# Four chained graph layers on one core: a row scale broadcast through DRAM instead of TensorE, and TensorE's float32 products gathered into groups

## The chip, the cores and the metric

The kernel runs on 1 of the 8 cores of a Trainium2 chip. The core has five engines with a queue of instructions each: TensorE (PE, products and transpositions into the eight PSUM banks), VectorE (DVE), ScalarE (ACT), GpSimd (POOL) and SyncE (SP, which here only issues DMAs). They meet at semaphores. The metric is the device time of one launch in microseconds.

## The reference, cut to what matters

There are 128 graphs of 128 nodes with 128 features. Four layers follow each other, each on the normalised and rectified result of the one before. Only the last one touches the changed product, so it is given whole, and the others in outline.

```python
h = relu(layernorm(x));  x = x + L0(h, adj)   # two convolutions, exp(-distance) * adj @ message, GRU
h = relu(layernorm(x));  x = x + L1(h, adj)   # adj @ (h @ theta) and h @ W_h, mixed by a gate, ELU
h = relu(layernorm(x));  x = x + L2(h, adj)   # h + relu(adj @ layernorm(h) @ W_rel + layernorm(h) @ W_root)
h = relu(layernorm(x));  x = x + L3(h, adj)

def L3(h, adj):
    agg = epsilon * h + einsum("bnm,bmd->bnd", adj, h)
    u = agg @ W1 + b1                                      # 512 hidden features
    u = u * rsqrt(mean(u * u, axis=-1) + 1e-6) * rms_weight
    return silu(u) @ W2 + b2
```

## The kernel before, in words

**Groups and stages.** The 128 graphs are taken four at a time, in 32 groups; nearly every tile is 128 x 4 x 128 float32. The work on a group is cut into six stages, N, A1, A2 (layer 0), B1 (layer 1), B2 (layer 2) and C (layer 3). In turn t the engines work on stage N of group t, A1 of group t-1, and so on up to C of group t-5: six groups are under way, and there are 37 turns. Stage C exists in turns 5 to 36 and A2 in turns 2 to 33, so turns 5 to 33 are full ones.

**What sets the order.** Each engine's instructions of a turn are written out by hand in one fixed sequence, `turn(t)` in each engine's block, with a semaphore wait ahead of each step. No engine overtakes in its own queue: a late step holds everything behind it.

**Two kinds of TensorE work.** Products that need float32 accuracy but have a wide moving operand are split: both operands are held as a rounded part (`_hi`) and a remainder (`_lo`) of type float32r, and three matmuls give hi·hi, hi·lo and lo·hi (`parts_product`, L384 to L386, with `split_product` and `two_products` around it). The other kind are full float32 products, four small ones of 128 columns for the four graphs (`per_graph`, L372), which the trace shows as 8 matmul records, and transpositions (`turned`, L378).

**Stage A2 on TensorE.** The second convolution has 17 taps. `odd_conv_taps` makes 8 steps of three matmuls, `even_conv_taps` 9 and `pair_conv_taps` 9. The same stage makes the distances (`left`, `right`, into bank 7), and after them the product of messages and masked affinities (`nmp`).

**Stage C, the scale.** `agg` is the product of `h3` and `adj_eps` in bank 1. ACT rounds it to `agg_hi` (L776) and copies it (L778), DVE makes `agg_lo` (L1028), and TensorE multiplies with the Gram matrix of W1 and with W1 itself (four hidden chunks, drained by ACT at L797 to L809). DVE turns the Gram product into `square` (L1044), whose sum over features is the sum of squares of the hidden row; TensorE makes that sum (L592), DVE adds a constant (`mean_square`, L1101), and POOL takes the power -1/2 (`rms_scale`, L1333). `rms_scale` has one number for each node on the partition of the node, but the hidden tiles have features on partitions and nodes along the row. So TensorE multiplies the column, repeated 128 times, with the identity: `rms_wide`, every node's scale along the row of every partition, in bank 0, and ACT copies it out (L855). DVE multiplies the four chunks with it (L1161, L1176), ACT takes tanh, DVE finishes the SiLU (L1172, L1178, L1196), and four `per_graph` calls multiply with W2 in bank 5.

**ACT's order around the distances** is: `odd_conv` (L731), row sums of the adjacency (L738), exp of the distances (L744), `h0_hi` and `h0` (L751, L752, from the transposition of `h0n`), `h3` of stage C (L759, four instructions), `h2` of stage B2 (L769, four), `agg_hi` and `agg` (L776, L778).

## Time and profile before

| | |
|---|---|
| Median of 3 runs | 1296.66 us (1295.83 to 1296.98) |
| The profiled execution | 1296.33 us |
| Its span in the trace | 1294.5 us |
| PE busy | 1226.0 us (95%) |
| DVE busy | 1145.1 us (88%) |
| ACT busy | 843.0 us (65%) |
| POOL busy | 616.4 us (48%) |
| DMA | 38.29 MB, mean 30 GB/s |

The profile is of one execution and has times in us unless ns is written. The busy share is an average over the whole span. The chain of waits is followed back from the last instruction. The view of who waited for whom sums the idle time of an engine just before an instruction by what released it. The timeline lists instructions in order of time, repeats merged. A matmul's duration in it includes the time in which the next one already runs, so the pace of TensorE is read from the distance between starts.

### The profile page before, as it was taken

The page shows a single profiled execution, that of the slowest core. Times are in us where ns is not written, and L with a number is a line of the kernel's source. Part 1 is how long each engine was busy: PE and PEld are TensorE (multiplying, and loading weights), DVE is VectorE, ACT ScalarE, POOL GpSimd, SP SyncE. Part 2 cuts the span into 40 slices and gives each one's busy share as a digit, 9 for nine tenths or more (in the row PEclk, how much of TensorE's full clock was granted, in tenths as well). Part 3 has the DMA queues.
Part 4 walks back from the last instruction along what each step waited for, and adds up shares of the span by engine and source line. Part 5 has one row for each costly group of instructions (what it writes and reads, how often), then busy time and mean ns, then how long its engine had stood idle before and what let it go on. Part 6 is the DMA issues. An engine that isn't in the chain of part 4 may idle for free.

```text
span 1294.5 us, 26946 instructions
## 1 busy us (share of the span) xinstructions
PE 1226.0 (95%) x8668; PEld 1129.9 (87%) x8668; DVE 1145.1 (88%) x3106; ACT 843.0 (65%) x1734; POOL 616.4 (48%) x686
## 2 busy tenths in 40 slices
PE   2999999999999999999999999999999999999665
PEld 2988999999999999999999999999999999998555
DVE  6588999999999999999999999999999999988763
ACT  1556667677676766777667676766767767676442
POOL 4344445544544455455445545544555454444421
PEclk9999999999999999999999999999999999999877
DMA  4010001111100011111001111100011100000000
GB/s 150 1 50 25 9 26 34 34 34 34 34 16 19 34 33 34 34 34 34 9 26 34 34 34 34 34 10 26 34 34 34 33 34 26 4 23 17 9 9 17
DMA packets 19289, 38.29 MB, mean 30 GB/s; under 512 B 2256, under 2 KB 2256, under 8 KB 19024
## 3 DMA queue, kind: packets, MB, share of 16 engines
q1 hardware_dynamic: 19152, 36.57, 8.4%
q8 instruction: 73, 1.20, 0.4%
q14 instruction: 64, 0.52, 0.1%
HBM read 28.18 MB, written 8.39 MB: 28 GB/s over the span
## 4 chain that ended last, share of the span: by engine, by line
PE 83%; DVE 9%; issue 5%; ACT 1%; DMA 1%; POOL 0%; DVEq 0%; SPq 0%; POOLq 0%; ACTq 0%
PE bank L372 23%; PE bank L384 18%; PE bank L385 17%; PE bank L386 17%; PE bank L378 4%; PE bank L592 2%; DVE perceptron L1161 2%; PE bank L667 1%; DVE hom L1137 1%; DVE h0n L973 1%; DVE silu L1172 1%; DMA rows<-in_rows_dram 1%; DVE hom L1132 1%; DVE norm_stats L961 1%; DVE mix L1154 1%
## 5 line engine op out<-in xcount | busy, mean ns | idle before, releaser
L1358 POOL TENSOR_TENSOR h_less_n<-h,candidate 128x512 f32<-128x512 f32 x32 | 41.1, 1286 | 329.6 <-ACT candidate L918 329.6
L384 PE MATMUL bank<-c_hi,weights_hi 128*128 128x256 f32 (+1 forms) x544 | 163.6, 301 | 0.0
L386 PE MATMUL bank<-c_hi,weights_lo 128*128 128x256 f32 (+1 forms) x544 | 156.5, 288 | 0.0
L385 PE MATMUL bank<-c_lo,weights_hi 128*128 128x256 f32 (+1 forms) x544 | 156.1, 287 | 0.0
L372 PEld LDWEIGHTS bank<-weights,silu 128*128 128x128 f32 x1024 | 127.5, 200 | 24.8 <-DVE silu L1172 22.2
L372 PE MATMUL bank<-weights,silu 128*128 128x128 f32 x1024 | 133.8, 287 | 9.1 <-DVE silu L1172 7.7
L1275 POOL TENSOR_TENSOR norm_scale<-norm_scale,minus_half 128x4 f32<-128x4 f32 x128 | 133.9, 1046 | 10.7
L1333 POOL TENSOR_TENSOR rms_scale<-mean_square,minus_half 128x4 f32<-128x4 f32 x32 | 33.3, 1041 | 216.7 <-DVE mean_square L1101 216.7
L384 PEld LDWEIGHTS bank<-c_hi,weights_hi 128*128 128x128 f32 x544 | 103.7, 191 | 0.4 <-issue 0.3
L385 PEld LDWEIGHTS bank<-c_lo,weights_hi 128*128 128x128 f32 x544 | 103.2, 190 | 0.1
L386 PEld LDWEIGHTS bank<-c_hi,weights_lo 128*128 128x128 f32 x544 | 103.1, 190 | 0.0
L855 ACT ACTIVATE rms_wide<-bank 128x512 f32<-128x512 f32 x32 | 19.2, 599 | 98.9 <-PE bank L372 98.9
L961 DVE BATCH_NORM_STATS2 norm_stats<-x 128x6 f32<-128x128 f32 x384 | 82.3, 275 | 1.2
L384 PE MATMUL bank<-pair_hi,pairs_hi 128*128 128x256 f32 x256 | 80.3, 314 | 0.0
L385 PE MATMUL bank<-pair_lo,pairs_hi 128*128 128x256 f32 x256 | 73.4, 287 | 0.0
L372 PEld LDWEIGHTS bank<-weights,h 128*128 128x128 f32 x512 | 67.8, 193 | 6.3
L386 PE MATMUL bank<-pair_hi,pairs_lo 128*128 128x256 f32 x256 | 73.2, 286 | 0.0
L384 PE MATMUL bank<-h_hi,weights_hi 128*128 128x512 f32 (+1 forms) x160 | 70.7, 442 | 2.0 <-DVE h_lo L1021 2.0
L967 DVE BATCH_NORM_AGGREGATE norm_moments<-norm_stats 128x2 f32<-128x6 f32 x512 | 49.0, 157 | 22.9 <-DVE norm_stats L961 21.9
L372 PE MATMUL bank<-weights,h 128*128 128x128 f32 x512 | 68.3, 277 | 0.0
L1161 DVE TENSOR_TENSOR perceptron<-perceptron,rms_wide 128x512 f32<-128x512 f32 x96 | 61.8, 695 | 5.7 <-ACT rms_wide L855 5.7
L386 PE MATMUL bank<-h_hi,weights_lo 128*128 128x512 f32 (+1 forms) x160 | 63.6, 398 | 0.0
(225 smaller groups left out, 4344.0 us busy)
## 6 DMA issues: line engine op xcount, KB each, us to landing
x_in<-in_x_dram SPq DMA_DIRECT2D x32, 256.0 KB, 2.7
adj<-in_adj_dram SPq DMA_DIRECT2D x32, 256.0 KB, 3.0
adj_rows<-in_adj_rows_dram SPq DMA_DIRECT2D x32, 256.0 KB, 3.7
out_dram<-result SPq DMA_DIRECT2D x32, 256.0 KB, 2.0
perceptron<-in_split_dram SPq DMA_DIRECT2D x1, 1088.0 KB, 10.2
perceptron<-in_split_dram SPq DMA_DIRECT2D x1, 944.0 KB, 5.2
weights<-in_weights_dram SPq DMA_DIRECT2D x1, 640.0 KB, 6.3
rows<-in_rows_dram SPq DMA_DIRECT2D x1, 256.0 KB, 7.9
```

Of the source, the lines that this page charges most:

```text
L372: last = pe.matmul(out[:, b, :], lhs(b), rhs(b), start=start and b == 0, stop=stop, skip_group_check=True)
L378: last = pe.transpose(out[:, b, :], tile[:, b, :], identity[:, :])
L384: pe.matmul(out, a_hi, hi, start=start, stop=False, skip_group_check=True)
L385: pe.matmul(out, a_hi, lo, start=False, stop=False, skip_group_check=True)
L386: return pe.matmul(out, a_lo, hi, start=False, stop=stop, skip_group_check=True)
L592: last = pe.matmul(bank[1][:, 0, b:b + 1], square[:, b, :], ones[:, 0:1], start=True, stop=True, skip_group_check=True)
L961: last = dve.bn_stats(norm.stats[:, b, :], tile[:, b, :])
L967: last = dve.bn_aggr(norm.moments[:, b, :], norm.stats[:, b, :])
L1161: dve.tensor_tensor(hidden[c][:, :, :], hidden[c][:, :, :], rms_wide[:, :, :], ALU.mult).then_inc(scaled_ready[c], 1)
L1275: pool.tensor_tensor(norm.scale[:, :], norm.scale[:, :], minus_half[:, :], ALU.pow).then_inc(norm.scale_steps, 1)
L1333: pool.tensor_tensor(rms_scale[:, :], mean_square[:, :], minus_half[:, :], ALU.pow).then_inc(rms_scale_ready, 1)
L1358: pool.tensor_tensor(h_less_n[:, :, :], h0[g % 2][:, :, :], candidate[:, :, :], ALU.subtract).then_inc(h_less_n_ready, 1)
```

## The change

The product that made `rms_wide` and its copy on ACT are gone. SP now stores `rms_scale` to a small DRAM tensor (4 rows of 128, element by element, since a column has to become a row), waits for it to land, and loads the 2 KB back to all 128 partitions. The sum of squares moves up, directly behind the last hidden chunk, and writes to bank 7 instead of bank 1; `mean_square` moves up in DVE's order with it. On TensorE the steps are reordered so that transpositions and `per_graph` products stand next to each other more often. Nothing else of ACT's, DVE's or POOL's order changes.

```diff
@@ sync: turn(t)
                 if t.C.real:
+                    sp.wait_ge(rms_scale_ready, t.C.upto())
+                    if t.C.past(2): sp.wait_ge(rms_wide_loaded, t.C.transfers(1, 2))
+                    with nc.allow_non_contiguous_dma(reason="one column per graph becomes a row"):
+                        sp.dma_start(d_scale[t.C % 2, :, :].rearrange("b n -> n b"),
+                                     rms_scale[:, :]).then_inc(scale_stored, 16)
+                    sp.wait_ge(scale_stored, t.C.transfers(1))
+                    if t.C.past(1): sp.wait_ge(scaled_ready[CHUNKS - 1], t.C.upto(1))
+                    sp.dma_start(rms_wide[:, :, :], d_scale[t.C % 2, :, :].partition_broadcast(P)).then_inc(rms_wide_loaded, 16)
                     if t.C.past(0): sp.wait_ge(result_ready, t.C.upto())
@@ tensor: turn(t)
-                    even_conv_taps(range(0, 1))
+                    even_conv_taps(range(0, 9)).then_inc(even_conv_done, 1)
...
                     per_graph(bank[7], lambda b: left[:, b, :], lambda b: right[:, b, :]).then_inc(dist_done, 1)
-                    even_conv_taps(range(1, 6))
...
-                    even_conv_taps(range(6, 9)).then_inc(even_conv_done, 1)
-                    pair_conv_taps(range(0, 2))
+                    pair_conv_taps(range(0, 3))
...
                     split_product(bank[1][:, :, :], "W1", 3 * P, agg_hi[:, :, :], agg_lo[:, :, :]).then_inc(hidden_done[3], 1)
+
+                    pe.wait_ge(hidden_ready[1], g.upto())
+                    for b in range(PER):
+                        last = pe.matmul(bank[7][:, 0, b:b + 1], square[:, b, :], ones[:, 0:1],
+                                         start=True, stop=True, skip_group_check=True)
+                    last.then_inc(rms_done, 1)
...
-                    pe.wait_ge(square_ready, g.upto())
-                    pe.wait_ge(hidden_ready[3], g.upto())
-                    for b in range(PER):
-                        last = pe.matmul(bank[1][:, 0, b:b + 1], square[:, b, :], ones[:, 0:1],
-                                         start=True, stop=True, skip_group_check=True)
-                    last.then_inc(rms_done, 1)
...
-                    pe.wait_ge(rms_scale_ready, g.upto())
-                    per_graph(bank[0], lambda b: rms_scale[:, b:b + 1].to_broadcast([P, P]),
-                              lambda b: identity[:, :]).then_inc(rms_wide_done, 1)
@@ scalar: turn(t)
-                g = t.C
-                if g.real:
-                    act.wait_ge(rms_wide_done, g.upto())
-                    if g.past(1): act.wait_ge(scaled_ready[CHUNKS - 1], g.upto(1))
-                    act.activation(rms_wide[:, :, :], bank[0][:, :, :], ACT.Copy).then_inc(rms_wide_ready, 1)
@@ vector: turn(t), now behind normalise(norm2b, ...), before behind f_hom
+                    dve.wait_ge(rms_done, g.upto())
+                    if g.past(1): dve.wait_ge(rms_scale_ready, g.upto(1))
+                    dve.tensor_scalar(mean_square[:, :], bank[7][:, 0, 0:PER], square_bias[:, :], HID * RMS_EPS,
+                                      ALU.add, ALU.max).then_inc(mean_square_ready, 1)
...
-                        dve.wait_ge(rms_wide_ready, g.upto())
+                        dve.wait_ge(rms_wide_loaded, g.transfers(1))
@@ gpsimd: turn(t)
-                    if g.past(1): pool.wait_ge(rms_wide_done, g.upto(1))
+                    if g.past(1): pool.wait_ge(scale_stored, g.transfers(1, 1))
                     pool.tensor_tensor(rms_scale[:, :], mean_square[:, :], minus_half[:, :], ALU.pow).then_inc(rms_scale_ready, 1)
```

The next rows are TensorE's queue in a full turn, in the changed kernel with its own line numbers (its L380, L386 and L392 to L394 are the L372, L378 and L384 to L386 of before). First, where the distances (`right,left`) stand. Before, one even tap has been made by then:

```order
L386 MATMUL bank<-c_hi,weights_lo 128x256
L378 MATMUL bank<-identity,h0n 128x128 x4
L372 MATMUL bank<-right,left 128x128 x4
L384 MATMUL bank<-c_hi,weights_hi 128x256
L385 MATMUL bank<-c_lo,weights_hi 128x256
L386 MATMUL bank<-c_hi,weights_lo 128x256
```

And the same place now, where all nine even taps have been made:

```order
L394 MATMUL bank<-c_hi,weights_lo 128x256
L386 MATMUL bank<-identity,h0n 128x128 x4
L380 MATMUL bank<-right,left 128x128 x4
L386 MATMUL bank<-identity,gru 128x128 x4
L392 MATMUL bank<-pair_hi,weights_hi 128x256
L393 MATMUL bank<-pair_lo,weights_hi 128x256
L394 MATMUL bank<-pair_hi,weights_lo 128x256
```

The transposition of `h0n` and the distances moved behind eight more even taps; only the transposition of `gru` and three pair taps are left between the distances and `agg`. Second, TensorE's queue from `agg` (`adj_eps,h`) to the Gram product (`agg_hi,gram_hi`), before:

```order
L372 MATMUL bank<-adj_eps,h 128x128 x4
L384 MATMUL bank<-pair_hi,pairs_hi 128x256
L385 MATMUL bank<-pair_lo,pairs_hi 128x256
L386 MATMUL bank<-pair_hi,pairs_lo 128x256
L372 MATMUL bank<-masked,message 128x128 x4
L384 MATMUL bank<-h_hi,weights_hi 128x512
L385 MATMUL bank<-h_lo,weights_hi 128x512
L386 MATMUL bank<-h_hi,weights_lo 128x512
L384 MATMUL bank<-agg_hi,gram_hi 128x512
```

And now:

```order
L380 MATMUL bank<-adj_eps,h 128x128 x4
L380 MATMUL bank<-masked,message 128x128 x4
L380 MATMUL bank<-weights,h_1 128x128 x4
L392 MATMUL bank<-h_hi,weights_hi 128x512
L393 MATMUL bank<-h_lo,weights_hi 128x512
L394 MATMUL bank<-h_hi,weights_lo 128x512
L392 MATMUL bank<-agg_hi,gram_hi 128x512
```

The message product (`weights,h_1`) came in from behind the hidden chunks, and one pair tap left. Third, the end of a turn on TensorE, up to the first odd tap (`128x4x66`) of the next turn, before:

```order
L667 MATMUL bank<-rel,adj 128x128 x4
L384 MATMUL bank<-nmp_hi,weights_hi 128x512
L385 MATMUL bank<-nmp_lo,weights_hi 128x512
L386 MATMUL bank<-nmp_hi,weights_lo 128x512
L372 MATMUL bank<-weights,silu 128x128 x4
L384 MATMUL bank<-x_conv_hi,weights_hi 128x512
L385 MATMUL bank<-x_conv_lo,weights_hi 128x512
L386 MATMUL bank<-x_conv_hi,weights_lo 128x512
L384 MATMUL bank<-x_conv_hi,weights_hi 128x512
L385 MATMUL bank<-x_conv_lo,weights_hi 128x512
L386 MATMUL bank<-x_conv_hi,weights_lo 128x512
L372 MATMUL bank<-weights,silu 128x128 x12
```

And now:

```order
L392 MATMUL bank<-x_conv_hi,weights_hi 128x512
L393 MATMUL bank<-x_conv_lo,weights_hi 128x512
L394 MATMUL bank<-x_conv_hi,weights_lo 128x512
L676 MATMUL bank<-rel,adj 128x128 x4
L380 MATMUL bank<-weights,silu 128x128 x16
L392 MATMUL bank<-c_hi,weights_hi 128x4x66
```

The first of the four W2 products, which stood ahead of the last two `x_conv` products, now stands with the other three behind `rel,adj`.

## Rows read from the trace of the kernel before

**Rows 1.** Busy time, share of the span and instructions of each engine.

```profile
PE 1226.0 (95%) x8668; PEld 1129.9 (87%) x8668; DVE 1145.1 (88%) x3106; ACT 843.0 (65%) x1734; POOL 616.4 (48%) x686
```

**Rows 2.** Chain of waits, around turn 20: start us, us, what.

```profile
698.46 0.79 PE bank L592 x8
...
735.88 0.79 PE bank L592 x8
```

**Rows 3.** Who waited for whom: engine line, releaser: us in total, times, longest.

```profile
DVE agg_lo L1028 <- ACT perceptron L778: 34.9, 32, 4.8
...
PEld bank L372 <- DVE silu L1172: 22.2, 32, 3.4
```

**Rows 4.** Timeline of PE, one turn: start us, us, engine line op tiles count.

```profile
712.29 2.84 PE L372 MATMUL bank<-weights,silu 128*128 128x128 f32 x24
714.88 0.37 PE L384 MATMUL bank<-c_hi,weights_hi 128*128 128x264 f32 x1
715.09 0.29 PE L385 MATMUL bank<-c_lo,weights_hi 128*128 128x264 f32 x1
...
718.00 0.28 PE L384 MATMUL bank<-c_hi,weights_hi 128*128 128x256 f32 x1
...
718.36 0.60 PE L378 MATMUL bank<-identity,h0n 128*128 128x128 f32 x4
718.80 1.06 PE L372 MATMUL bank<-right,left 96*128 96x128 f32 x8
...
719.81 0.28 PE L385 MATMUL bank<-c_lo,weights_hi 128*128 128x256 f32 x1
...
723.79 1.05 PE L372 MATMUL bank<-adj_eps,h 128*128 128x128 f32 x8
```

**Rows 5.** Timeline of ACT, the same turn, from the exp of the distances.

```profile
719.89 0.60 ACT L744 ACTIVATE masked<-bank 128x512 f32<-128x512 f32 x1
...
721.34 1.65 ACT L759 ACTIVATE h<-x,norm_bias,norm_scale 128x128 f32<-128x128 f32 x4
722.88 1.65 ACT L769 ACTIVATE h<-x,norm_bias,norm_scale 128x128 f32<-128x128 f32 x4
...
724.88 0.60 ACT L776 ACTIVATE agg_hi<-bank 128x512 fp32r<-128x512 f32 x1 [0.35 <-PE bank L372]
```

**Rows 6.** Timeline of DVE, the same turn, with the idle time before and its releaser.

```profile
726.00 0.69 DVE L1028 TENSOR_TENSOR agg_lo<-bank,agg_hi 128x512 fp32r<-128x512 f32 x1 [0.87 <-ACT perceptron L778]
...
735.91 0.42 DVE L1095 TENSOR_TENSOR f_hom<-bank,deg_scale 128x256 f32<-128x256 f32 x1 [0.21 <-PE bank L386]
...
741.19 1.60 DVE L1142 SCALAR_TENSOR_TENSOR mix<-gate_tanh,hom 128x512 f32<-128x512 f32 x1
...
744.45 1.88 DVE L1161 TENSOR_TENSOR perceptron<-perceptron,rms_wide 128x512 f32<-128x512 f32 x3
...
750.27 0.68 DVE L1196 SCALAR_TENSOR_TENSOR silu<-silu,perceptron 128x512 f32<-128x512 f32 x1
```

**Rows 7.** Timeline of POOL, the same turn.

```profile
737.00 1.02 POOL L1333 TENSOR_TENSOR rms_scale<-mean_square,minus_half 128x4 f32<-128x4 f32 x1 [6.57 <-DVE mean_square L1101]
```

**Rows 8.** DMA issues: tiles, queue, count, KB each, median us from issue to landing.

```profile
x_in<-in_x_dram SPq DMA_DIRECT2D x32, 256.0 KB, 2.7
...
out_dram<-result SPq DMA_DIRECT2D x32, 256.0 KB, 2.0
...
rows<-in_rows_dram SPq DMA_DIRECT2D x1, 256.0 KB, 7.9
columns<-in_columns_dram SPq DMA_DIRECT2D x1, 13.0 KB, 1.6
```

**Rows 9.** Timeline of DVE in the last turn, at the scaling.

```profile
1283.06 1.90 DVE L1161 TENSOR_TENSOR perceptron<-perceptron,rms_wide 128x512 f32<-128x512 f32 x3 [2.96 <-ACT rms_wide L855]
```

**Rows 10.** Timeline of PE in turn 34, the first W2 product.

```profile
1231.22 5.47 PE L372 MATMUL bank<-weights,silu 128*128 128x128 f32 x32 [2.35 <-DVE silu L1172]
```

**Rows 11.** Stretches: us, busy of PE, PEld, DVE, ACT, POOL, granted clock, DMA share, GB/s.

```profile
1232.00:1234.00 2.00, 2.00 (x11) 2.00 (x11) 2.00 (x5) 0.72 (x1) 0.00 (x0) 0.50 0.00 0
```

More of the change, by code:

```diff
@@ L661, in turn @@
                     split_product(bank[5][:, :, :], "ih", 0 * P, x_conv_hi[:, :, :], x_conv_lo[:, :, :], start=False).then_inc(r_done, 1)
-                g = t.B2
-                if g.real:
-                    pe.wait_ge(rel_ready, g.upto())
-                    for b in range(PER):
-                        last = pe.matmul((bank[1], bank[6])[b // 2][:, b % 2 * 2 + 1, :], adj[g % 4][:, b, :], rel[:, b, :],
-                                         start=False, stop=True, skip_group_check=True)
-                    last.then_inc(conv_rel_done, 1)
                 g = t.A2
```

59 lines of the change are left out of this document (27 added, 32 removed).

## The prediction

> **What bounds the kernel now.** I read the busy shares first: PE 95%, DVE 88% [rows 1]. Two engines that full mean that PE's length alone may not tell the time. The chain of waits then gives the period of a full turn: the sum of squares (L592) starts at 698.46 and again at 735.88, so a turn takes 37.42 us [rows 2]. Next, who waits for whom: PE's weight loads wait 22.2 us in total for the first SiLU product, and DVE waits 34.9 us for ACT's copy of `agg` [rows 3], in nearly every turn. Those are the two joints of a loop that runs through both engines: DVE makes `agg_lo`, works down its queue to the SiLU products, PE takes these with W2, goes on into the next turn's convolution, distances and `agg`, ACT rounds `agg`, and DVE makes the next `agg_lo`. The timelines give its pieces. From the start of `agg_lo` (726.00) to the end of the last SiLU product (750.27 + 0.67 = 750.94) is 24.94 us of DVE with one idle gap of 0.21 [rows 6]. In this kernel the last SiLU product has a little slack and the first one has none; the loop is full all the same.
>
> **The removed product.** `rms_wide` is one `per_graph` call. Its price: the distances are the same kind of call, and from their start (718.80) to the second matmul behind them (719.81) is 1.01, of which 0.12 is the first one's column time (718.00 to 718.36 is three of them), so 0.89 us [rows 4]. PE also stops waiting at the first SiLU product. All of this is PE time.
>
> **The grouping.** Does a change of kind cost something that a group saves? Behind the three W2 calls, 712.29 to 715.09 is 2.80 us; less 0.13 for one odd matmul it is 2.67 = 3 x 0.89 [rows 4]. One call alone costs 0.89 as well. A cost of s per group would make these 3x + s and x + s, so s = 0. The bound below: the first split matmul behind a call starts 0.21 before its successor (714.88, 715.09) instead of 0.13, and six groups fewer a turn could be worth 6 x 0.08 = 0.5 us. I take 0, since the two sums agree.
>
> **The moved distances: the main term.** ACT's order is unchanged, and in it `h3` stands behind the exp of the distances and `h0`. The distances start at 718.80, exp at 719.89, `h3` at 721.34 and it ends at 722.99 [rows 4, 5]: 4.19 us from the start of the distances. Before, PE had the distances, eight even taps, the `gru` transposition and two pair taps to do in that time and came to `agg` at 723.79, later than needed. Now it has 0.89 (distances) + 0.44 (`gru`, the spacing of 718.36 to 718.80) + 3 taps x 0.36 = 2.41, and stands still for about 4.24 - 2.41 = 1.8 us in every full turn. ACT then has `h2` first: it is done with it 5.6 us after the start of the distances (722.88 + 1.54 - 718.80), after which `agg_hi` and `agg` take 724.88 to 726.00, 1.12 us [rows 5, 6]. So `agg_lo` starts 6.74 us after the distances.
>
> **The loop after.** Counted from the start of `agg_lo`:
> - DVE to the last SiLU product: 24.94 - 0.21 = 24.73. `mean_square` is moved inside this stretch and adds nothing.
> - All four W2 calls are now one group at the end, so the last one is followed by the taps: 0.05 + 0.89.
> - 24 odd matmuls 3.12 (714.88 to 718.00), nine even taps 9 x 0.36 = 3.27, the `h0n` transposition 0.44 [rows 4].
> - From the distances to `agg_lo`: 6.74.
>
> The sum is 39.24, against 37.42: +1.8 us a turn. This is the likeliest value. What could make it smaller is DVE's stretch. `rms_scale` runs at 737.00 before and about 4.4 us earlier after, since `mean_square` no longer waits behind `f_hom`; POOL's three sums behind it [rows 7] then lie beside other DVE work. DVE's operations on two SBUF tiles are slow beside POOL: `mix` takes 1.60 us where the SiLU product of the same shape takes 0.68 [rows 6], and two neighbours of `mix` are slowed likewise, by some 2 us in all. Moved earlier, POOL meets `h1_lo`, `c_lo` and `h_col_lo`, which are of that kind, and the products read from PSUM, which are not. I bound the gain by 0 and 1.2 us, and take 0. [...]
>
> Under that there is a floor from PE alone: it gives up 0.89 and at most 0.5 of waits and takes on 1.8 and a 0.1 to 0.3 wait for `square`, so a turn is not under 38.1 (+0.7). Above, +2.1: the 0.21 gap before `f_hom` stays and DVE meets POOL a little worse.
>
> The loop needs A2 and C together: 28 turn-to-turn steps from turn 5 to turn 33. 28 x 1.8 = 50.4.
>
> **The trip through DRAM.** The sum of squares now follows the last hidden chunk and is done about 5.3 us after the start of `agg_lo`; DVE reaches `mean_square` at 6.4, POOL is done with the power at 7.7. DVE needs `rms_wide` at 744.45 - 726.00 = 18.4 [rows 6]. That leaves 10.7 us for two DMAs with an issue each. Nothing in the trace writes 4-byte elements. Nearest rows: a store of 256 KB lands in 2.0, the small `columns` load in 1.6, a load of 256 KB in 2.7, and the one broadcast, `rows`, in 7.9 behind larger ones [rows 8]. The store has four times the pieces of `columns` (512 against 128), so between 1.6 and 6.4; the load between 2.7 and 7.9. I take 3 and 3, near the unqueued rows: landed about 7 us after the power, hidden by 3 to 4 us. At both upper ends (14.3) DVE would wait 4 us. SP's next waits, `result_ready` and the next `x_in`, come later than that in the turn, so they are not delayed.
>
> The Trainium skill, "DMA: Bandwidth & Descriptors", section "Specifications", says that under 512 B a DMA does a read-modify-write. It speaks against this store. By it the store would lie toward its upper end, 6.4; the sum would be the same, since 6.4 + 3 still fits in 10.7.
>
> In the last turns the cover is gone. In turn 36 DVE waits 2.96 us for `rms_wide` and scales at 1283.06 [rows 9]. There the power would end about 0.9 earlier, at 1280.3 (the sum of squares no longer waits for chunk 3), then 3 + 3 and two small gaps: 1286.5, +3.4 us. In turn 35 some 1 us more. Together +4.5, between +2 and +12.
>
> **The sum.** 1296.3 + 50.4 + 4.5 = 1351 us. The profiled execution took 1296.33 (span 1294.5 and 1.8 outside), 0.3 under the median of the runs, which makes no difference here. The likeliest case's own range is 1296 + 28 x 0.7 + 2 = 1318 to 1296 + 28 x 2.1 + 12 = 1367.
>
> **Rivals.**
> 1. *PE's own length sets the time, and the stall is filled (faster).* If the loop through DVE has slack that I don't see and `h3` is ready in time, a turn shrinks by 0.89 + 0.4: 1296 - 28 x 1.3 + 5 = 1265 us. For it: PE is 95% busy and the removed product is on its queue in every turn. Against it: the order of ACT puts `h3` behind the exp, and 4.24 against 2.41 us has no free variable. It decides from the point where the stall is under 1.3 us a turn. The half way, a stall of just that size, is no change. Chance 6%, and 3% for no change.
> 2. *The clock falls in the stall.* In turn 34 PE waits 2.35 us after several shorter gaps, and the next W2 calls take 5.47 instead of 4 x 0.89 = 3.6 us, with a granted clock of 0.50 (1.2 instead of 2.4 GHz) [rows 10, 11]. A 1.8 us stall each turn is near that, and a second shorter one before the last W2 call comes with it. For about 2 us lost each time, in half of the turns: 1351 + 28 = 1379; in all, 1407. Against it: before, no full turn has such a gap to judge by. The Trainium skill, "TensorE: Matmul & The Clock Gate", section "What's actually happening", says that throttled is the default state and activity releases it. Chance 13%.
> 3. *The trip through DRAM is late.* DVE stands before the scaling by 1 to 4 us each turn: 1351 + 28 x 2.5 = 1421. For it: 512 pieces of 4 bytes, and two round trips in series. Against it: 10.7 us of room. Chance 9%.
> 4. *The change does not do what it says:* grouping brings its 0.5 us a turn after all, but not in the loop's pieces. In the loop only the taps' neighbours count, so 1351 - 28 x 0.1 = 1348. It is inside the first case.
>
> **Chances.** The forecast's case 69%, rival 2 13%, rival 3 9%, rival 1 9% with its half way. Slower by over 0.2% (what a measurement here can tell from no change) 0.91, within 0.2% 0.03, faster 0.06. The range reaches from the low end of the first case to the half-turn case of rival 2: 1316 to 1385; it leaves out rival 1, most of rival 3 and the worse half of rival 2.
>
> **What would show each step.** In the timeline, PE idle of about 1.8 us before `agg`, released by ACT's `h3`; a period of 39.2 us between two sums of squares; PE waiting before the last W2 call for the last SiLU product; DVE's wait for ACT's copy of `agg` growing from 0.9 to about 3 us. DVE should not wait for the DMA before the scaling in full turns, and should by about 6 us in the last. The spacing of `per_graph` calls should stay 0.89 in a group. A granted clock under 1.0 in full turns is rival 2; a wait of DVE for `rms_wide` there is rival 3. No PE idle before `agg` would make the forecast wrong.

## The result, and the profile after

The changed kernel took 1493.2 us (median of 4 runs, 1489.5 to 1496.5), the kernel before, on the same chip, 1296.8 us (median of 4, 1295.8 to 1297.6). The ratio is 1.151, with a 95% interval of 1.149 to 1.154. The forecast was 1351 us with a range of 1316 to 1385. The direction was right, but the loss is 196 us instead of 54, and the time lies outside the range.

The page of the changed kernel, first busy time by engine, then the shares of the chain of waits:

```profile
PE 1252.8 (84%) x8412; PEld 1144.4 (77%) x8412; DVE 1114.3 (75%) x3106; ACT 821.6 (55%) x1702; POOL 623.7 (42%) x686
...
DMA 30%; PE 27%; DVE 14%; issue 12%; ACT 9%; POOL 6%; POOLq 0%; DVEq 0%; ACTq 0%; SPq 0%
DMA scale_dram<-rms_scale 20%; PE bank L380 10%; DMA rms_wide<-scale_dram 10%; PE bank L392 5%; PE bank L394 5%; PE bank L393 5%; ACT h L751 3%; DVE perceptron L1148 3%; ACT h L761 2%; POOL rms_scale L1320 2%; DVE silu L1159 2%; DVE norm2b_stats L948 2%; DVE agg_lo L1015 1%; POOL pair L1315 1%; ACT h L744 1%
```

PE was busy for 95% of the span [rows 1] and is now at 84%, with 256 matmuls fewer. Its busy time is nevertheless up by 27 us. The two transfers of the new trip make 30% of the chain. Who waits for whom (total us, times, longest):

```profile
DVE perceptron L1148 <- DMA rms_wide<-scale_dram: 150.4, 32, 14.6
PEld bank L380 <- DVE silu L1159: 119.2, 32, 17.5
...
DVE agg_lo L1015 <- ACT perceptron L770: 80.6, 32, 5.0
...
PE bank L380 <- ACT h L751: 52.6, 32, 3.1
```

The first of these did not exist before, and the last one only in three turns (7.6 us in all); the other two are the ones of [rows 3], grown from 22.2 and 34.9 us. Now one full turn along the chain (start us, us, what). It starts with `agg_lo`:

```profile
782.09 0.69 DVE agg_lo L1015
...
788.61 1.14 POOL rms_scale L1320
789.77 10.49 DMA scale_dram<-rms_scale
```

The load then begins at 800.27 (`rms_wide<-scale_dram` on SyncE's queue). The same turn on DVE (start us, us, operation, and in brackets the idle time before it with its releaser):

```profile
793.23 1.64 DVE L1100 TENSOR_TENSOR h_col_lo<-rel,h_col_hi 128x512 fp32r<-128x512 f32 x1
...
803.55 1.90 DVE L1148 TENSOR_TENSOR perceptron<-perceptron,rms_wide 128x512 f32<-128x512 f32 x3 [4.09 <-DMA rms_wide<-scale_dram]
...
809.37 0.68 DVE L1183 SCALAR_TENSOR_TENSOR silu<-silu,perceptron 128x512 f32<-128x512 f32 x1
...
825.22 0.69 DVE L1015 TENSOR_TENSOR agg_lo<-bank,agg_hi 128x512 fp32r<-128x512 f32 x1 [2.45 <-ACT perceptron L770]
```

And on PE:

```profile
806.43 5.47 PE L380 MATMUL bank<-weights,silu 128*128 128x128 f32 x32 [2.81 <-DVE silu L1159]
811.66 0.37 PE L392 MATMUL bank<-c_hi,weights_hi 128*128 128x264 f32 x1
...
818.51 1.06 PE L380 MATMUL bank<-right,left 96*128 96x128 f32 x8
822.75 1.16 PE L380 MATMUL bank<-adj_eps,h 128*128 128x128 f32 x8 [1.63 <-ACT h L751]
```

The stretch of the W2 products (us, busy of PE, PEld, DVE, ACT and POOL, granted clock, DMA share, GB/s):

```profile
804.00:808.00 4.00, 1.56 (x9) 1.57 (x10) 4.00 (x8) 3.42 (x6) 0.00 (x0) 0.86 0.02 4
808.00:812.00 4.00, 4.00 (x28) 4.00 (x28) 4.00 (x9) 3.07 (x6) 0.00 (x0) 0.71 0.00 0
812.00:816.00 4.00, 4.00 (x35) 4.00 (x34) 3.65 (x19) 1.64 (x7) 3.11 (x5) 1.00 0.00 0
```

Where the 196 us lie: POOL's first `rms_scale` starts at 146.1 (before: 138.1) and the last at 1463.9 (before: 1280.2). So 8 us come ahead of the first, 175.7 in the 31 steps between them, and 12.3 behind the last. Of the 175.7, the 28 steps from turn 5 to turn 33 have 152.0 (the power of turn 33 starts at 1345.2, before at 1185.1), and the last three have 23.7. A full turn takes 42.9 us: seven powers between 617.1 and 874.3, six turns. That is 5.4 us more than the 37.4 before.

### The profile page after: what moved, and what is told of

Read it like the earlier page. It is cut to its first block, busy times and chain, and to the rows that moved or that the text cites. A ratio compares the mean times of both kernels' runs of the same rounds, so it can differ in the third digit from the quotient of the medians.

```text
span 1490.5 us, 26401 instructions
## 1 busy us (share of the span) xinstructions
PE 1252.8 (84%) x8412; PEld 1144.4 (77%) x8412; DVE 1114.3 (75%) x3106; ACT 821.6 (55%) x1702; POOL 623.7 (42%) x686
## 4 chain that ended last, share of the span: by engine, by line
DMA 30%; PE 27%; DVE 14%; issue 12%; ACT 9%; POOL 6%; POOLq 0%; DVEq 0%; ACTq 0%; SPq 0%
DMA scale_dram<-rms_scale 20%; PE bank L380 10%; DMA rms_wide<-scale_dram 10%; PE bank L392 5%; PE bank L394 5%; PE bank L393 5%; ACT h L751 3%; DVE perceptron L1148 3%; ACT h L761 2%; POOL rms_scale L1320 2%; DVE silu L1159 2%; DVE norm2b_stats L948 2%; DVE agg_lo L1015 1%; POOL pair L1315 1%; ACT h L744 1%
## 5 line engine op out<-in xcount | busy, mean ns | idle before, releaser
L1345 POOL TENSOR_TENSOR h_less_n<-h,candidate 128x512 f32<-128x512 f32 x32 | 41.1, 1285 | 538.7 <-ACT candidate L905 538.7
L380 PE MATMUL bank<-weights,silu 128*128 128x128 f32 x1024 | 162.3, 330 | 121.5 <-DVE silu L1159 113.1
L380 PEld LDWEIGHTS bank<-weights,silu 128*128 128x128 f32 x1024 | 153.9, 240 | 129.9 <-DVE silu L1159 119.2
L1148 DVE TENSOR_TENSOR perceptron<-perceptron,rms_wide 128x512 f32<-128x512 f32 x96 | 60.6, 687 | 150.4 <-DMA rms_wide<-scale_dram 150.4
L392 PE MATMUL bank<-c_hi,weights_hi 128*128 128x256 f32 (+1 forms) x544 | 158.4, 291 | 2.3 <-DVE c_lo L1070 1.3
L394 PE MATMUL bank<-c_hi,weights_lo 128*128 128x256 f32 (+1 forms) x544 | 156.6, 288 | 0.0
L1262 POOL TENSOR_TENSOR norm_scale<-norm_scale,minus_half 128x4 f32<-128x4 f32 x128 | 133.4, 1042 | 10.7
L864 ACT ACTIVATE silu<-perceptron,half_rms 128x512 f32<-128x512 f32 x64 | 42.7, 714 | 143.6 <-DVE perceptron L1148 143.6
L392 PEld LDWEIGHTS bank<-c_hi,weights_hi 128*128 128x128 f32 x544 | 103.0, 189 | 3.3 <-issue 3.2
L394 PEld LDWEIGHTS bank<-c_hi,weights_lo 128*128 128x128 f32 x544 | 102.6, 189 | 0.0
L380 PE MATMUL bank<-adj_eps,h 128*128 128x128 f32 x256 | 39.8, 302 | 52.6 <-ACT h L751 52.6
L1015 DVE TENSOR_TENSOR agg_lo<-bank,agg_hi 128x512 fp32r<-128x512 f32 x32 | 22.1, 691 | 80.6 <-ACT perceptron L770 80.6
L380 PEld LDWEIGHTS bank<-adj_eps,h 128*128 128x128 f32 x256 | 33.4, 204 | 59.7 <-ACT h L751 59.7
L392 PE MATMUL bank<-pair_hi,pairs_hi 128*128 128x256 f32 x256 | 78.8, 308 | 0.0
L392 PE MATMUL bank<-h_hi,weights_hi 128*128 128x512 f32 (+1 forms) x160 | 71.7, 448 | 4.6 <-DVE gate_tanh L1113 4.6
L1290 POOL TENSOR_TENSOR masked<-masked,adj 128x512 f32<-128x512 f32 x32 | 41.0, 1280 | 80.3 <-ACT masked L736 80.3
L394 PE MATMUL bank<-pair_hi,pairs_lo 128*128 128x256 f32 x256 | 73.8, 288 | 0.0
L736 ACT ACTIVATE masked<-bank 128x512 f32<-128x512 f32 x32 | 19.1, 597 | 96.4 <-PE bank L380 96.4
```

Of the source, the lines that this page charges most:

```text
L380: last = pe.matmul(out[:, b, :], lhs(b), rhs(b), start=start and b == 0, stop=stop, skip_group_check=True)
L392: pe.matmul(out, a_hi, hi, start=start, stop=False, skip_group_check=True)
L394: return pe.matmul(out, a_lo, hi, start=False, stop=stop, skip_group_check=True)
L864: act.activation(silu[c][:, :, :], hidden[c][:, :, :], ACT.Tanh, scale=half_rms[:, c:c + 1]).then_inc(silu_tanh_ready[c], 1)
L1015: dve.tensor_tensor(agg_lo[:, :, :], bank[1][:, :, :], agg_hi[:, :, :].bitcast(F32), ALU.subtract).then_inc(agg_lo_ready, 1)
L1148: dve.tensor_tensor(hidden[c][:, :, :], hidden[c][:, :, :], rms_wide[:, :, :], ALU.mult).then_inc(scaled_ready[c], 1)
```

## The experiments

Twelve kernels were run, all beside the kernel before on the same chip. I name each by its label and give the length of a full turn as the distance between POOL's powers of `rms_scale` around 600 to 900 us.

### The change in two halves

`e1_group_only`: the new orders on PE and DVE, without the trip. The product and ACT's copy stay.

```diff
-  sp.dma_start(d_scale[...].rearrange("b n -> n b"), rms_scale)
-  sp.dma_start(rms_wide, d_scale[...].partition_broadcast(P))
+  per_graph(bank[0], rms_scale.to_broadcast, identity)   # PE, behind the first rel products
+  act.activation(rms_wide, bank[0], ACT.Copy)
```

> The changed kernel's order of TensorE, with rms_wide made by the product again (in its old place between the two pairs of rel/root products) and copied by ACT; no DMA for it. Theory A (the time is lost in two places: DVE waits for a DRAM trip of about 13.7 us where 9.7 us of room exist, and TensorE waits for h3 behind the moved distances): only the second is left, the loop is 38.3 to 39.2 us a turn, so 1296 + 28 x (0.9 to 1.8) = 1321 to 1347 us, with 1.6 us of TensorE idle before agg in each turn. Theory B (the new order of TensorE costs most, and DVE's wait for the DMA only takes the place of waits that it would have elsewhere): stays near the changed kernel, over 1430 us.

`e2_dram_only`: PE's order of before with the sum of squares moved forward, and the trip.

> TensorE's order of the kernel before, except that the sum of squares follows the last hidden chunk and rms_wide comes through DRAM as in the changed kernel. Theory A: DVE waits about 4 us before the scaling; from the start of agg_lo to the last SiLU product 28 us, then W2 0.9, then 11.1 us to the next agg_lo as before: 40.0 to 40.7 us a turn, 1296 + 28 x (2.6 to 3.3) + some 25 us in the last turns = 1394 to 1413 us. Theory B: 1270 to 1300 us, since TensorE is rid of 0.89 us a turn.

Measured: e1 1360.0 us, ratio 1.048 (1.045 to 1.051), turn 39.4 us. e2 1506.1 us, ratio 1.161 (1.157 to 1.165), turn 43.5 us. The two halves cost 63 and 209 us where the whole costs 196, so they don't add up. e1's timeline of PE has the stall of the forecast:

```profile
724.48 1.16 PE L372 MATMUL bank<-adj_eps,h 128*128 128x128 f32 x8 [1.63 <-ACT h L752]
```

e2 is slower than the whole change although it has no such stall. In before's order the first W2 product stands ahead of two `x_conv` products on PE's queue, and they wait behind it for the late SiLU:

```profile
760.03 2.08 PE L380 MATMUL bank<-weights,silu 128*128 128x128 f32 x8 [3.72 <-DVE silu L1162]
```

The stretch behind it, with the granted clock third from the end:

```profile
760.00:764.00 4.00, 3.97 (x16) 3.61 (x17) 4.00 (x8) 3.56 (x7) 0.00 (x0) 0.63 0.00 0
```

After 3.7 us of idle time one product takes 2.08 us instead of 0.9, at a granted clock of 0.63. Both expectations on e2 missed, theory A's by 90 us: I had priced the trip by what it adds to DVE alone. A part of e2's loss is not the trip's either. In e2 DVE's `h_lo` takes 1.63 us in the median, as in e5 below, which is before's order with the early sum alone and costs 28 us by itself. The trip in before's order so costs about 1506.1 - 1325.2 = 181 us.

### Who makes the store slow

`e3_store16`: the DRAM tensor is laid out by node, so the store has 128 pieces of 16 bytes. DVE then reads the wide scale with a stride.

```diff
-  sp.dma_start(d_scale[t.C % 2, :, :].rearrange("b n -> n b"), rms_scale[:, :])
+  sp.dma_start(d_scale[t.C % 2, :, :], rms_scale[:, :])
-  rms_wide = sb("rms_wide", [P, PER, P])
+  rms_nodes = sb("rms_nodes", [P, P, PER]); rms_wide = rms_nodes.rearrange("p n b -> p b n")
```

> The changed kernel, with the DRAM tensor laid out as (node, graph): the store has 128 pieces of 16 bytes instead of 512 of 4 bytes, the load is the same 2 KB to each partition, and DVE reads rms_wide with a stride of 16 bytes. If the number of pieces sets the store's time: it lands in 2 to 3 us, the trip is 6 to 8 us, DVE does not wait for it in full turns, and the kernel takes what the order alone costs plus the last turns, 1325 to 1355 us. If the write to DRAM and the read behind it are slow for any small store: DVE still waits 4 us a turn and the time stays within 1470 to 1500 us. If the strided read is slow on DVE: the four scalings take 1.2 us instead of 0.68, 2 us a turn, 1380 us.

Measured: 1386.0 us, ratio 1.068 (1.064 to 1.073). The transfers by issue (KB each, us to landing), then DVE's scaling among the groups (busy, mean ns, idle time before it):

```profile
rms_nodes<-scale_dram SPq DMA_DIRECT2D x32, 256.0 KB, 4.2
...
scale_dram<-rms_scale SPq DMA_DIRECT2D x32, 2.0 KB, 1.4
```

```profile
L1147 DVE TENSOR_TENSOR perceptron<-perceptron,rms_nodes 128x512 f32<-128x512 f32 x96 | 98.3, 1079 | 11.4 <-DMA rms_nodes<-scale_dram 11.4
```

The same 2 KB land in 1.4 us in the median (1.4 to 2.8) instead of 8.4 to 10.9, and DVE's wait for the trip falls from 150.4 us to 11.4. What it costs is the stride: 1079 ns a scaling instead of 687, so 1.6 us a turn for four. The third case of the expectation (1380 us) came closest. Of the loss, 107 us are gone.

`e9_store_one_graph`: is it the number of pieces? One graph's 128 values alone are stored and spread over all four.

```diff
-  sp.dma_start(d_scale[t.C % 2, :, :].rearrange("b n -> n b"), rms_scale[:, :])
+  sp.dma_start(d_scale[t.C % 2, 0:1, :].rearrange("b n -> n b"), rms_scale[:, 0:1])
-  sp.dma_start(rms_wide, d_scale[t.C % 2, :, :].partition_broadcast(P))
+  sp.dma_start(rms_wide, d_scale[t.C % 2, 0:1, :].to_broadcast([PER, P]).partition_broadcast(P))
```

> The changed kernel, but only one graph's scales are stored, in 128 pieces of 4 bytes instead of 512, and the load spreads this one graph's 128 values over all four graphs' places (the other three graphs are scaled by the first one's values). VectorE reads as in the changed kernel. Theory A (the store's 8.4 to 10.5 us go by its number of pieces): the store takes 1.4 to 3 us, VectorE no longer waits for the wide scale, and the kernel takes what the grouping without the trip takes, 1340 to 1370 us. Rival B (a store of 4-byte pieces, or the scattered side of it, is slow at any number): the store stays over 6 us and the kernel over 1430 us.

Measured: 1642.1 us, ratio 1.266. Theory A fell clearly. A quarter of the pieces still takes 7.2 to 9.8 us, and the load, now 512 reads of the same 512 bytes, went from 5.0 to 10.0:

```profile
769.83 7.19 DMA scale_dram<-rms_scale
777.03 10.19 DMA rms_wide<-scale_dram
```

That left two readings: 4-byte pieces are slow anywhere, or pieces that land side by side are. `e10_dma_probe` puts one extra store and one extra load a turn on SyncE's queue of a kernel with the product (e7, below), in six forms in turn:

```diff
+  store k: tight (b n), one graph tight, one graph 64 bytes apart, tight (n b), all 64 bytes apart, one graph 512 bytes apart
+  load k: 2 KB to all partitions, 4 x the same 512 bytes, 512 bytes once, 2 KB, 2 KB in 512-byte pieces, 128 different rows
```

> The grouping without the trip (as e7), and on SyncE's queue, each turn, one extra store of the scales to DRAM and one extra load, which nothing waits for but the queue itself. Six forms take turns, five or six times each. Stores: 512 pieces of 4 bytes side by side (as in the changed kernel), 128 of 4 bytes side by side (as e9), 128 of 4 bytes 64 bytes apart, 128 of 16 bytes side by side (as e3), 512 of 4 bytes 64 bytes apart, 128 of 4 bytes 512 bytes apart. Loads to all partitions: one 2 KB source (128 pieces of 2 KB), one 512-byte source read 512 times, one 512-byte source read 128 times, 2 KB again, one 2 KB source in 512 pieces of 512 bytes, and 128 different sources of 2 KB. Theory A (pieces that share a small stretch of DRAM are written one after another): the stores 64 and 512 bytes apart take 1.4 to 3 us, the ones side by side 7 to 10 us. Rival B (4-byte pieces are slow wherever they go): all the 4-byte stores take 7 to 10 us. Rival C (number of pieces): 128 pieces under 3 us, 512 over 7 us, which e9 already speaks against. For the loads, A makes one source read many times slow (512 reads of the same 512 bytes 10 us, 128 reads of 2 KB 5 us) and 128 different sources 2.7 us; if instead the number of pieces decides, both forms with 512 pieces take 10 us alike. The kernel itself stays at 1288 to 1300 us if such transfers cost the engines nothing.

Each store is timed from its issue to the issue of the load that waits for it. A store from SyncE's queue of 512 pieces of 4 bytes side by side:

```profile
822.06 0.38 SPq L365 DMA_DIRECT2D tight<-rms_scale  x1
831.23 0.33 SPq L375 DMA_DIRECT2D scratch<-tight  x1
```

And 128 pieces of 4 bytes, 64 bytes apart:

```profile
668.98 0.33 SPq L365 DMA_DIRECT2D one_by<-rms_scale  x1
670.38 0.33 SPq L375 DMA_DIRECT2D scratch<-one  x1
```

| store to DRAM | us, 5 or 6 times |
|---|---|
| 512 x 4 bytes, side by side | 8.8 to 11.4 |
| 128 x 4 bytes, side by side | 7.3 to 8.0 |
| 128 x 4 bytes, 64 or 512 bytes apart | 1.40 to 1.44 |
| 128 x 16 bytes, side by side | 1.4 to 2.1 |
| 512 x 4 bytes, 64 bytes apart | 2.5 to 3.1 |

| load to SBUF | us to landing |
|---|---|
| one 2 KB source, 128 pieces | 3.2 to 6.4 |
| the same 512 bytes, 512 times | 9.8 to 10.2 |
| the same 512 bytes, 128 times | 2.8 to 3.0 |
| one 2 KB source in 512 pieces | 3.1 to 3.3 |
| 128 different sources of 2 KB | 2.7 to 2.8 |

So a small size alone does not make the store slow (4 bytes apart: 1.4 us), nor does lying side by side alone (16 bytes: 1.4 to 2.1 us, in e3 up to 2.8), nor the number alone: 512 pieces spread out take less than half the time of 128 packed. What was slow each time is many small pieces in a short stretch of DRAM. Counted by 512 bytes, the two slow stores put 128 pieces into each, the 16-byte one 32, and the ones 64 bytes apart 8. In all forms the pieces came from 128 partitions, so whether that matters was not tried. For loads the number of readers of one short source matters likewise: 512 reads of 512 bytes take 10 us, 128 reads of them 3, and 512 reads spread over 2 KB 3 as well. The 2 KB load in 128 pieces took 5.0 to 6.4 us right behind the packed 4-byte store (once 3.2) and 3.8 to 4.2 behind the 16-byte one, so the store's form bears on the load behind it too. The Trainium skill, "DMA: Bandwidth & Descriptors", section "Specifications", says that under 512 bytes a DMA does a read-modify-write. This case does not contradict it, but it does not bear it out as a price for small pieces: 4 bytes took 1.4 us where they stood alone. That neighbours then rewrite a shared stretch one after another would fit both; no run here shows the mechanism.

### The moved distances, and the grouping by itself

`e4_group_h3first` gives ACT an order to match e1: `h3` and `h2` ahead of the exp of the distances and `h0`.

> As the run with the order alone (product instead of DRAM), and on ACT h3 and h2 are made ahead of the exp of the distances and of h0. Theory A: the TensorE idle before agg is gone and agg_hi no longer stands behind h2; the loop falls by 1.8 to 2.5 us a turn against the order alone, to 36.3 to 37.4 us: 1265 to 1298 us. If the idle before agg has another cause than ACT's order, the time stays at that of the order alone. If groups save 0.5 us a turn, it lies 10 us under the kernel before or more.

Measured: 1345.5 us, ratio 1.037. It missed. The stall ahead of `agg` is gone, but other waits grow, because POOL's `masked` and the powers behind it now wait for the later exp:

```profile
POOL masked L1296 <- ACT masked L756: 109.8, 32, 4.1
...
DVE x L1006 <- PE bank L378: 42.0, 32, 2.4
DVE h1n L966 <- POOL norm_scale L1268: 39.5, 29, 2.6
```

In e1 the first of these was 86.8 us and the second 37.3, and the third was not among the long ones. I read it so that the distances are needed early by two chains, and that ACT's order can serve only one of them; what each wait costs was not taken apart. `e7_group_conv_back` puts the taps back around the distances, in e1. `e8_after_conv_back` does it in the changed kernel.

```diff
-  even_conv_taps(range(0, 9)).then_inc(even_conv_done, 1)
+  even_conv_taps(range(0, 1))
   ... h0n, distances ...
+  even_conv_taps(range(1, 6))
   ... gru ...
+  even_conv_taps(range(6, 9)).then_inc(even_conv_done, 1)
-  pair_conv_taps(range(0, 3))
+  pair_conv_taps(range(0, 2))
   ... agg ...
+  pair_conv_taps(range(2, 3))
```

> The grouping without the trip (as e1), with the convolution taps, and so the distances, back where they stood before; messages, rel and the second layer's products stay grouped. Theory A (the 39.3 us a turn of e1 are the stall before the aggregation, which the late distances make through ScalarE's order; grouping itself is worth nothing): 37.3 to 37.8 us a turn, 1292 to 1312 us. Rival B (the other grouped pieces cost the time): over 38.8 us a turn, 1340 to 1360 us. If grouping gives something by itself (0.5 us a turn or more) it is under 1285 us.

> The changed kernel with the taps and distances back where they stood before, the trip through DRAM kept. Theory A (the turn is one loop: aggregation, rms_scale, trip, scaling, SiLU, second layer, next aggregation, and the stall before the aggregation lies in it): 1.2 to 1.8 us a turn less than the changed kernel's 43.1, so 1440 to 1462 us. Rival B (the trip's lateness already covers the distances, so the stall is no part of the loop): 1480 to 1500 us.

Measured: e7 1291.5 us (5 runs), ratio 0.995 (0.993 to 0.996), turn 37.1 us. e8 1435.3 us, ratio 1.107 (1.104 to 1.110), turn 41.1 us. Both speak for theory A, each just below the low end of its range. With e1 and the change they make a square:

| | distances early | distances late |
|---|---|---|
| product | 1291.5 (e7) | 1360.0 (e1) |
| trip | 1435.3 (e8) | 1493.2 (the change) |

Late distances cost 68 us with the product and 58 us with the trip; the trip costs 144 and 133.

`e5_before_early` is the kernel before with only the sum of squares moved forward. `e12_group_late_sum` is e7 with the sum of squares back in its old place, so only messages, rel and W2 products are grouped.

> The kernel before, with only the sum of squares (TensorE, now in bank 7 right behind the fourth first-layer product) and VectorE's mean_square moved forward; the wide scale is still a product. Theory A (early sum is free, product's place set nothing): 37.3 to 37.6 us a turn, 1290 to 1302 us. Rival B (the early sum makes the first-layer products or the embedding product in bank 7 wait on VectorE): 1 to 2 us a turn more, 1325 to 1355 us.

> Of the change only the grouping that moves no distances: messages ahead of the first layer, rel and the second layer behind the x_conv products; the product for the wide scale, the taps, the distances and the sum of squares as before. Theory A (each float32 product put beside another saves TensorE 0.08 us at the switch back to the split products; no other wait moves): 0.25 to 0.4 us a turn under the kernel before, 1284 to 1292 us. Rival B (the later second layer or messages make a new wait, or the switches cost nothing): 1295 us or more.

Measured: e5 1325.2 us, ratio 1.022 (1.019 to 1.025), turn 38.3 us, in rival B's range, though not by the waits in bank 7 that it named. e12 1286.4 us, ratio 0.991 (0.990 to 0.993), turn 37.0 us, in theory A's range, though not by its mechanism (see the grouping below): the quickest kernel of the study that computes everything, 10 us under the kernel before. What e5 pays for is on DVE, min/median/max ns around 600 to 900 us:

```profile
L1074 DVE TENSOR_TENSOR h_lo<-h,h_hi x7: 691/1636/1636, 634.2 to 864.0; 128x512 fp32r<-128x512 f32 x7
L1079 DVE TENSOR_TENSOR c_lo<-c,c_hi x7: 1776/1778/1778, 635.7 to 865.6; 128x512 fp32r<-128x512 f32 x7
```

And in the kernel e7, where `h_lo` starts a little ahead of POOL:

```profile
L1074 DVE TENSOR_TENSOR h_lo<-h,h_hi x8: 691/691/691, 620.3 to 880.0; 128x512 fp32r<-128x512 f32 x8
L1079 DVE TENSOR_TENSOR c_lo<-c,c_hi x8: 1776/1776/1776, 620.9 to 880.6; 128x512 fp32r<-128x512 f32 x8
```

With the power earlier, POOL's sums behind it run beside `h_lo` and `c_lo`, and these take 1.6 to 1.8 us instead of 0.67. `c_lo` is as slow in e7, so it has slack. What differs is `h_lo`, and PE's `hom_het` products, which need it, start late in e5. The Trainium skill, "SBUF — State Buffer", section "Who interferes with whom", says that a DVE instruction with two SBUF inputs contends with a POOL instruction that reads SBUF, and that the port they share is an exclusive lock. The rows agree: in e5 and e7 `h_lo` takes 0.69 or 1.64 us, and where it starts just ahead of POOL's `x_h`, as in the changed kernel, it is `x_h` that takes 2.10 us instead of 1.28. There are lengths between the two as well: `hom` and `x_conv_lo` take 1.09 and 1.22 us in the kernel before, beside POOL.

e10 pays the same price. Its `h_lo` took 1.75 us in the median, a turn 38.0 us, and the kernel 1320.6 us where e7 took 1291.5 and 1288 to 1300 were expected, although no engine's work waits for its transfers except POOL's next power, long after. I read this as a small shift that lets POOL come first; what shifts it was not tried and stays open.

### Both faults out

`e11_conv_back_store16` joins e8 and e3.

> The changed kernel with the taps and distances back where they stood before (as e8) and the scales stored in 16-byte pieces (as e3). Theory A (the two faults add up: stall 1.74 us a turn, slow store; what stays is VectorE's strided scaling, 1.6 us a turn): e3's 1386 less 28 x 1.74, so 1325 to 1345 us. Rival B (with the store at 1.4 us the trip fits its room, and the missing product shows as a gain of 0.81 us a turn against e7's 1291.5): 1265 to 1285 us.

Measured: 1326.7 us, ratio 1.023 (1.020 to 1.026), theory A. In the stretch 200 to 600 us PE is busy for 97% and DVE, with its strided scalings, for 95%; PE waits for the last SiLU product in nearly every turn (20.3 us in all):

```profile
200.00:600.00 400.00, 388.45 (x2754) 357.50 (x2753) 381.02 (x1014) 271.55 (x555) 207.07 (x225) 1.00 0.12 37
```

`e13_short_trip` takes the stride away too, at the price of a scale in the wrong order: the 2 KB are stored by node and loaded flat, so each node is scaled with the value of another and only the times count.

```diff
-  sp.dma_start(rms_nodes[:, :, :], d_scale[t.C % 2, :, :].partition_broadcast(P))
+  sp.dma_start(rms_wide[:, :, :], d_scale[t.C % 2, :, :] read as one row of 512, .partition_broadcast(P))
```

> The changed kernel with the taps and distances back (as e8), the scales stored in 16-byte pieces (as e3), but loaded as a flat row of 2 KB, so that VectorE reads the wide scale side by side as before; each node and graph is then scaled with the value of another, and only the times count. Theory A (a trip of 1.4 + 4 us fits the room of 10.7 us that the prediction gave it, so TensorE is the bound again and saves the product's 0.81 us a turn against e7's 37.1): 1262 to 1275 us. Rival B (the early rms_scale on GpSimd and the load beside VectorE's work make VectorE's small products late, as in e10, and cost as much as the product): 1285 to 1320 us.

Measured: 1275.5 us, ratio 0.984 (0.982 to 0.986), turn 36.4 us, half a microsecond above theory A's range. SyncE's queue and DVE in one turn:

```profile
606.44 0.33 SPq L357 DMA_DIRECT2D scale_dram<-rms_scale  x1
607.86 0.33 SPq L360 DMA_DIRECT2D rms_wide<-scale_dram  x1
...
616.23 1.89 DVE L1149 TENSOR_TENSOR perceptron<-perceptron,rms_wide 128x512 f32<-128x512 f32 x3
```

The load lands about 4 us after its issue, at 612, 4 us before DVE wants it. DVE waits for nothing there, and a turn is 0.75 us shorter than e7's, where the product's price is 0.89 us. The idea of the change is sound if the trip fits its room. No kernel here has the right order and no stride at once.

## Why the prediction was off, step by step

**The trip through DRAM: the step that failed.** It is the price of the store. The forecast took 3 + 3 us "near the unqueued rows", with bounds of 1.6 to 6.4 for the store and 2.7 to 7.9 for the load. The load kept inside its bounds (3.3 in this turn, median 5.0). The store took 10.5 us in this turn and 8.4 to 10.9 over the whole run, outside its upper bound. That bound came from the number of pieces, four times `columns` [rows 8], and e9 and e10 show that the number alone is not what counts: no row of before packs so many small pieces into a short stretch.

The room was 1 us too large as well. POOL's power was due 7.7 us after `agg_lo` and came at 788.61 + 1.13 - 782.09 = 7.65. But DVE was to reach the scaling at 18.4 and stood ready at 803.55 - 4.09 - 782.09 = 17.4, because its work beside POOL had become shorter. The forecast had bounded that gain by 0 and 1.2 us in the loop, and had left it out of the room. So 10.5 + 3.3 = 13.8 us in a room of 9.7 is the wait, 4.09 measured. Since the wait is the difference of a long trip and its room, an error of 7 us on the store went from "hidden" to the main term. By the square of e7, e1 and e8 the trip is 133 to 144 of the 196 us. The forecast did say, with 9% on the rival, that at both upper ends DVE would wait 4 us. (14.3 - 10.7 is 3.6.) A wait of 4 us came, but by other terms: the store above its upper end, the load well below it, and the smaller room.

**The loop.** Set beside the turn from 782.09 to 825.22, 43.13 us, the terms of the forecast's 39.24 read so:

| piece | forecast | measured |
|---|---|---|
| `agg_lo` to the end of the last SiLU product | 24.73 | 27.96 |
| from there to the first tap | 0.94 | 1.61 |
| taps and `h0n` to the distances | 6.83 | 6.85 |
| distances to the next `agg_lo` | 6.74 | 6.71 |

The last two rows, read from [rows 4 to 6], held within 0.03 us. The first is 24.73 + 4.09 of wait - 0.86. The forecast's loop without the late trip is e1's: 39.33 us in nearly every turn, against 39.24. That close a match is partly luck. In e1 the first piece is 24.17, 0.56 shorter than forecast, and the second 1.59, 0.65 longer: PE comes to its four W2 calls of 3.49 us only 1.90 before the last SiLU product ends, so there PE's own queue and not the SiLU product sets the next step.

**The moved distances.** Right in mechanism: PE idles 1.63 us before `agg` (forecast 1.8), released by ACT's `h3` (the forecast read 4.19 us up to the end of `h3` and went on with 4.24; 1.8 follows from either), and DVE's wait for ACT's copy grew from 0.87 [rows 6] to 2.45 (forecast about 3). Against the kernel before, which the forecast starts from, e1 costs 62 us and 1.9 us a turn, where 50 and 1.8 were forecast. Against e7, the same kernel with early distances, they cost 1360.0 - 1291.5 = 68 us and 2.3 us a turn, since e7 itself is 0.3 us a turn quicker than the kernel before.

**The grouping.** Taken as 0 with a bound of 0.5 us a turn. e12 shows 37.44 - 36.97 = 0.47 us a turn and 10 us in all, though it has only three groups fewer, which at the 0.08 each of e12's theory A would be 0.24. The forecast's sum holds: a change of kind costs nothing. In both kernels, in every turn from 400 to 1000 us, a `per_graph` call takes 0.81 us to the next start where a split product follows, and the first split matmul then takes 0.07 to 0.09 more; where another call follows it takes 0.89 itself. What e12 gains are short waits that the forecast did not look for. Before, PE stands at two places for what DVE makes (start us, us, operation):

```profile
726.42 0.40 PE L386 MATMUL bank<-h_hi,weights_lo 128*128 128x512 f32 x1
726.79 0.47 PE L384 MATMUL bank<-agg_hi,gram_hi 128*128 128x512 f32 x1
...
746.89 0.39 PE L386 MATMUL bank<-nmp_hi,weights_lo 128*128 128x512 f32 x1
747.33 1.16 PE L372 MATMUL bank<-weights,silu 128*128 128x128 f32 x8
```

The same places in e12, and the two calls that follow each other in a group:

```profile
722.94 0.40 PE L386 MATMUL bank<-h_hi,weights_lo 128*128 128x512 f32 x1
723.17 0.39 PE L384 MATMUL bank<-agg_hi,gram_hi 128*128 128x512 f32 x1
...
743.05 1.05 PE L684 MATMUL bank<-rel,adj 128*128 128x128 f32 x8
743.94 3.74 PE L372 MATMUL bank<-weights,silu 128*128 128x128 f32 x32
```

From 726.42 to 726.79 are 0.37 us instead of 0.23: the Gram product starts 0.10 behind the end of `agg_lo` (726.00 + 0.69). From 746.89 to 747.33 are 0.44 instead of 0.23, where PE's weight loads wait for the first SiLU product [rows 3]. With the matmul behind each of them, the first place costs 0.20 us a turn and the second 0.3. In e12 other work stands there, and both are gone. Whether the changed kernel gains anything from this under its longer waits, no run shows.

**DVE beside POOL.** The contention moved, as forecast. `mix` is down from 1.60 [rows 6] to 0.69 and `h_col_lo` up to 1.64. DVE's own work up to the scaling became 1.1 us a turn shorter, which lies inside the bound of 1.2, but I had taken 0. Of this 0.86 is left in the table, as the gap before `f_hom` stayed (0.24), which the forecast had let fall. In e5 and e10 the same shift hit `h_lo`, which has no slack, and cost 0.9 us a turn. So the early sum of squares was not free for every order; the forecast had priced it at nothing.

**The rivals.** The late trip (third, priced 1421) is what happened, with a wait at the upper end of its 1 to 4 us (3.8 to 4.9 in turns 5 to 31), and 1351 + 28 x 4 = 1463 would have been its price there. The clock (second) came with it: after 2.81 us of idle time the W2 products run at a granted clock of 0.86 and 0.71. Four calls take 5.23 us from start to start where they take 3.49 in e7. Only 0.67 of that is lost to the loop, since the last W2 call has to wait for its SiLU product until 810.05 in any case. In 16 of the 28 turns from 5 to 32 the first tap comes 1.4 to 2.7 us behind the last SiLU product instead of 0.97, which is some 11 us in all by the trace. The stall of the forecast alone did not lower it: in e1's turn the granted clock stays at 1.00 through the 1.63 us of idle time before `agg` and behind it:

```profile
720.00:724.00 4.00, 2.85 (x25) 2.63 (x23) 2.58 (x16) 2.67 (x7) 1.92 (x2) 1.00 0.10 16
724.00:728.00 4.00, 3.52 (x28) 3.40 (x29) 1.55 (x5) 3.40 (x9) 3.60 (x6) 1.00 0.50 181
```

So the second rival came with the third, not by itself, and the forecast had given them chances as if they were apart. The faster rival did not come.

**The ends.** Forecast +4.5 us for the last turns, between +2 and +12. Measured 23.7 us between the powers of turn 33 and turn 36 and 12.3 behind the last one, 36 in all. In e13, with the quick store, DVE waits for the load only twice, 10.5 us in all. Another 8 us come ahead of the first power, where the forecast had nothing; no run takes them apart. In the last three turns DVE has less to do and waits longer:

```profile
1402.10 1.89 DVE L1148 TENSOR_TENSOR perceptron<-perceptron,rms_wide 128x512 f32<-128x512 f32 x3 [4.44 <-DMA rms_wide<-scale_dram]
...
1440.94 1.90 DVE L1148 TENSOR_TENSOR perceptron<-perceptron,rms_wide 128x512 f32<-128x512 f32 x3 [11.78 <-DMA rms_wide<-scale_dram]
...
1478.42 1.89 DVE L1148 TENSOR_TENSOR perceptron<-perceptron,rms_wide 128x512 f32<-128x512 f32 x3 [14.64 <-DMA rms_wide<-scale_dram]
```

## What to carry to other kernels

Where a transfer is judged "hidden", its price is a difference, and an unmeasured duration needs a bound from its pattern (how many small pieces share a short stretch, who reads the same bytes), not from its size or its number of pieces alone. The room is a forecast too: what makes an engine quicker takes it away. In a kernel whose loop runs through two full engines, follow the loop piece by piece; here two pieces that come from rows of the same turn held within 0.03 us, and the one that no row shows decided. A change that moves several things is worth taking apart: here the grouping was worth 10 us, a trip that is short enough 16 us against the product (e13 beside e7, though e13 scales with the wrong values), and the slow store and the late distances hid both.

## What the runs showed of the hardware

- Stores from 128 partitions to DRAM: 128 pieces of 4 bytes side by side took 7.3 to 8.0 us, the same pieces 64 bytes apart 1.4 us; 512 pieces 8.8 to 11.4 against 2.5 to 3.1 us; 16-byte pieces side by side 1.4 to 2.8 us.
- Loads: 512 reads of the same 512 bytes took 9.8 to 10.2 us, 512 reads spread over 2 KB 3.1 to 3.3 us. A load of 2 KB to all partitions took 5.0 to 6.4 us (once 3.2) right behind the packed 4-byte store, and 3.8 to 4.2 behind the 16-byte one.
- A float32 tensor-by-tensor product on DVE with one operand at a stride of 16 bytes took 1079 ns instead of 687.
- Four float32 products of 128 columns cost PE 0.89 us wherever they stand: 0.89 to the next start in front of others of their kind, or 0.81 in front of a split product whose first matmul then takes 0.08 more.
- With two SBUF inputs, `h_lo` on DVE took 0.69 us, or over 1.6 beside a sum on POOL; where it started first, POOL's sum took 2.10 instead of 1.28.
- The sum of squares, four matmuls with one column each (eight records in the trace), holds PE as long as a per-graph product of 128 columns does, 0.8 us.
